# Query and key pieces in float32r on half of TensorE's rows, even and odd heads on opposite halves, row maxima three heads ahead

## The chip, the cores and the metric

The kernel runs on all 8 cores of one Trainium2 chip. Each core runs the same program on its own half image (4 images, top or bottom half; an odd core's image is flipped), and no core waits for another. The time of a run is device microseconds of the slowest core. Each core has five engines that work side by side and meet at semaphores: TensorE (PE, matrix products; its weight loads are listed as PEld), VectorE (DVE), ScalarE (ACT), GpSimd (POOL) and SyncE (SP, which here only issues transfers).

## The reference

Two layers on `x` of shape (4, 32, 64, 64). Layer 0 runs three attention blocks and then a 3x3 convolution; layer 1 is a convolution whose 3x3 weights are computed for each pixel. The change is in the attention. Cut to what matters:

```python
HEADS, SF, E, DH = 8, 4, 144, 18        # 3 blocks x 4 spans of 1024 pixels x 8 heads
for wr, br, wqkv, we, be in three_blocks:
    cols = unfold(t)                     # 288 rows (32 channels x 9 taps), 4096 pixels
    cols_n = layernorm_cols(cols, ln_g, ln_b)
    xr = einsum('bdn,ed->ben', cols_n, wr) + br
    q, k, v = split(xr.T @ wqkv.T)       # 144 each, 18 a head
    # spans of 1024 pixels; each pixel attends within its span
    attn = softmax(einsum('bhsnd,bhsmd->bhsnm', q, k) * DH ** -0.5)
    o = einsum('bhsnm,bhsmd->bhsnd', attn, v)
    t = fold(einsum('ben,fe->bfn', o, we) + be + cols)
x = x + (t0 + elu(conv3x3(t)))           # then layer 1
```

The scores can be large, so the row maximum is taken off before the exponential, and the products of `q` and `k` need more exactness than one bf16 product gives.

## The kernel before

A *head* in the program is one of 3 x 4 x 8 = 96 (block, span, head) triples, `STEPS`. Its 1024 x 1024 score matrix is worked off in 8 tiles of 128 rows, each in two halves of 512 columns. One tile is a *slot*; there are 768 slots, and every engine's program is one loop over them, `for slot in range(SLOTS)`, with `n, i = slot // 8, slot % 8`.

In each slot TensorE does, for head `n`:
- `p2` twice (L986 to L991): scores, transposed, of 128 keys against 512 queries into the bank `score[half]`. The negative row maximum rides along as extra rows of the operands, so the bank holds score minus maximum.
- `p1` twice (L978 to L984): the same product for head `n + AHEAD` (two heads on), only to find its row maxima, into one of the three banks of `two`.
- `pv` once (L993 to L1001): exponentials times values, four products on four column groups, 8 instructions since float32 takes two each.

The order of `p1` and `p2` alternates with slot and half (L1093 to L1099), and `pv` of slot `i - 2` stands between the two halves. ScalarE takes the exponential of each score bank (`exps`, L1262 to L1268), VectorE the maximum of each `two` bank (`row_max`, L1522 to L1525). With two score banks, `p2` waits for the exponential two before it (L988); with three banks `p1` waits for the third maximum before it (L981).

Each of `q` and `k` is cut in three bf16 pieces, high, middle and low; six products of pieces are kept, so 6 x 18 = 108 rows (`PROD`), and 3 rows for the maximum make 111 (`PROW`). The pieces are made by chunks of 512 pixels: VectorE scales (`scale`), ScalarE makes the high piece (`high_part`, L1240), VectorE the rest (`residue`, L1513), GpSimd (in the prologue ScalarE) the middle piece and GpSimd (for chunk 1 VectorE) the low one (`middle_part` L1800, `low_part` L482). They are stored to `qkp` in HBM (`store_part`), and `load_qk` (L552) reads each head's rows into the ring of four buffers `Q6`, `K6`, doubled and tripled as the six products need.

The maxima of a head are turned: `split_c` (L1527) makes three bf16 pieces in five small steps, `turn_c` (L1004) transposes them on TensorE through `aux[1]`, `take_c` copies, and `store_c` (L1270) sends them by a DMA of ScalarE's queue into the last rows of `Q6`. In before this happens for head `n + 1` while head `n` is worked off: the turn stands after slot 4 of its 8, and head `n + 1` starts only when `c_stored` says that they have landed (L1084).

Other work is put between the slots by tables. A chunk of 512 pixels (21 of the 24 are in the loop) has 32 slots from `CHUNK_SLOT` on: squares and high parts of the image on ScalarE in its slots 0 to 4, statistics in 4, an inverse square root of 13 VectorE steps in 5 to 11, the query and key products on TensorE in 9 to 16 (`qkv`, 128x128 weights), spread and rest in 12 and 18, values in 21 to 25 (`v_tokens`, 128x128 weights of float32r). `FOLD_SLOT` and `LOAD_SLOT` place the output projections (`fold`, 4 slots each), `WEIGHT_SLOTS` the weight products of the next block. All of these stand on TensorE after the second half of their slot.

Before the loop, in the prologue, the maxima of the first `AHEAD` heads are made by `p1` alone.

## Time and profile before

| | before |
|---|---|
| median of 3 runs | 1769.44 us (1765.18 to 1771.56) |
| the profiled execution, its own time | 1766.72 us |
| its span (slowest core, 7) | 1764.9 us |
| spans of the 8 cores | 1752.4 to 1764.9 us, granted clock 0.967 to 0.971 |
| PE busy | 1647.4 us, 93% |
| PEld busy | 672.0 us, 38% |
| DVE busy | 1295.9 us, 73% |
| ACT busy | 1069.0 us, 61% |
| POOL busy | 426.1 us, 24% |
| chain that ended last | PE 74%, DVE 8%, DMA 7%, SPq 4%, ACT 4% |

The span is from the first to the last instruction of a core; the run's own time is 1.8 us more. Busy is the time in which an engine had at least one instruction under way. A matmul's recorded length holds its latency, and consecutive ones overlap: what one costs in a row of them is the distance between two starts. A clock of 1.00 is 2.4 GHz, 0.50 is 1.2 GHz. The loop begins at about 110 us and row maxima end at about 1603 us.

### The profile page before, as it was taken

How to read it: one execution, taken by the hardware profiler on the slowest of the kernel's cores; microseconds unless marked ns; L12 is line 12 of the kernel's file. 1: busy time of each engine (PE TensorE's matmuls, PEld its weight loads, DVE VectorE, ACT ScalarE, POOL GpSimd, SP SyncE). 2: the span in 40 equal slices, each digit the busy share in tenths (PEclk: the TensorE clock that was granted, in tenths of full speed). 3: DMA queues.
4: the chain of work that ended last, by engine and by line, in shares of the span. 5: the costliest groups of instructions: out<-in, count | busy, mean ns of one | idle time of the engine just before them, and what ended most of it. 6: DMA issues, size and time to landing. Idle time of an engine off the chain costs nothing.

```text
span 1764.9 us, 36059 instructions; the slowest of 8 cores (1752.4 to 1764.9 us)
## 1 busy us (share of the span) xinstructions
PE 1647.4 (93%) x13350; PEld 672.0 (38%) x13350; DVE 1295.9 (73%) x2717; ACT 1069.0 (61%) x2046; POOL 426.1 (24%) x512
## 2 busy tenths in 40 slices
PE   4699999999999999999999999999999999998399
PEld 2533343334344334334333333433433342322166
DVE  4688877788688788788887687886888885873243
ACT  2347676676576676676776666676677764756010
POOL 3412212223323232221231332232123232210000
PEclk9879999999999999999999999999999999999689
DMA  3231123223323133122133242132222232123220
GB/s 110 82 93 47 54 73 98 63 75 113 101 74 114 51 86 120 41 76 74 52 115 95 67 125 73 56 116 66 73 67 72 74 113 85 52 83 73 56 69 5
DMA packets 111409, 138.21 MB, mean 78 GB/s; under 512 B 41570, under 2 KB 72922, under 8 KB 111105
## 3 DMA queue, kind: packets, MB, share of 16 engines
q1 hardware_dynamic: 108641, 135.31, 26.4%
q8 instruction: 106, 1.74, 0.4%
q10 hardware_dynamic: 2592, 0.59, 0.2%
q14 instruction: 70, 0.57, 0.1%
HBM read 102.00 MB, written 33.05 MB: 77 GB/s over the span
## 4 chain that ended last, share of the span: by engine, by line
PE 74%; DVE 8%; DMA 7%; SPq 4%; ACT 4%; issue 2%; POOL 0%; ACTq 0%; DVEq 0%
PE wsum L1000 19%; PE score L990 18%; PE two L983 17%; PE aux L973 4%; DVE mxs L1525 4%; PE aux L929 4%; PE aux L952 4%; PE score L1179 3%; DMA Q<-cT 3%; ACT Pt L1267 2%; DMA K<-qkp 1%; PE aux L939 1%; PE aux L901 1%; ACT squares L1304 1%; SPq L566 1%
## 5 line engine op out<-in xcount | busy, mean ns | idle before, releaser
L1525 DVE TENSOR_REDUCE mxs<-two 128x1 f32<-128x512 f32 x1536 | 1032.3, 686 | 307.8 <-PE two L983 298.8
L1267 ACT ACTIVATE Pt<-score 128x512 f32<-128x512 f32 x1536 | 886.9, 598 | 476.6 <-PE score L990 466.0
L990 PE MATMUL score<-Q,K 111*128 111x512 bf16 x1536 | 594.7, 388 | 34.0 <-DMA Q<-cT 17.4
L983 PE MATMUL two<-K,Q 108*128 108x512 bf16 x1536 | 584.5, 391 | 9.5 <-DVE mxs L1525 7.1
L1000 PE MATMUL wsum<-Pt,Vh 128*32 128x256 f32 x6144 | 475.3, 393 | 0.1
L990 PEld LDWEIGHTS score<-Q,K 111*128 111x128 bf16 x1536 | 149.6, 98 | 320.3 <-ACT Pt L1267 153.6
L1000 PEld LDWEIGHTS wsum<-Pt,Vh 128*32 128x32 f32 x6144 | 131.2, 108 | 299.8 <-issue 217.7
L983 PEld LDWEIGHTS two<-K,Q 108*128 108x128 bf16 x1536 | 152.8, 100 | 235.8 <-DVE mxs L1525 112.6
L1804 POOL CAST parts<-resid 128x512 bf16<-128x512 f32 (+1 forms) x63 | 31.8, 505 | 426.7 <-DVE resid L1518 426.6
L929 PE MATMUL aux<-x_split,w_split 128*128 128x512 f32 (+1 forms) x322 | 121.6, 477 | 1.2 <-POOL x_split L1747 1.2
L1788 POOL TENSOR_TENSOR OPc<-OPc,Rb 120x396 f32<-120x396 f32 (+2 forms) x66 | 65.4, 1029 | 152.2 <-DMA tq<-t_pad 152.2
L952 PE MATMUL aux<-w_split,x_split 128*128 128x144 f32 (+1 forms) x644 | 99.6, 296 | 0.0
L1747 POOL TENSOR_TENSOR x_split<-blocks,x_split 128x512 fp32r<-128x512 f32 (+1 forms) x72 | 85.8, 1192 | 39.0 <-ACT x_split L1311 36.1
L952 PEld LDWEIGHTS aux<-w_split,x_split 128*128 128x128 f32 (+1 forms) x644 | 86.5, 193 | 10.6 <-issue 0.6
L973 PE MATMUL aux<-OPc,wes 121*32 121x256 f32 (+3 forms) x1152 | 78.7, 408 | 4.5 <-DVE OPc L1690 4.5
L476 POOL TENSOR_TENSOR sums<-blocks 128x512 f32<-128x512 f32 x23 | 29.5, 1282 | 182.7 <-DMA blocks<-t_pad 182.7
L1770 POOL COPY Vh<-Vall 128x144 f32<-128x144 f32 x96 | 29.2, 306 | 172.8 <-PE wsum L1000 118.0
L929 PEld LDWEIGHTS aux<-x_split,w_split 128*128 128x128 f32 (+1 forms) x322 | 62.0, 199 | 23.1 <-issue 1.6
L486 POOL TENSOR_TENSOR parts<-resid,parts 128x512 bf16<-128x512 f32 (+1 forms) x69 | 63.2, 918 | 29.3 <-ACT parts L1252 24.2
L479 POOL TENSOR_TENSOR sums<-squares 128x512 f32<-128x512 f32 x23 | 29.1, 1267 | 150.5 <-ACT squares L1304 150.3
L1179 PE MATMUL score<-x_split,w_split 128*128 128x512 f32 (+1 forms) x224 | 55.1, 404 | 0.0
L1304 ACT ACTIVATE squares<-blocks 128x512 f32<-128x512 f32 (+1 forms) x72 | 44.6, 627 | 12.4 <-DMA blocks<-t_pad 12.4
(183 smaller groups left out, 1060.7 us busy)
## 6 DMA issues: line engine op xcount, KB each, us to landing
qkp<-parts SPq DMA_DIRECT2D x48, 384.0 KB, 3.0
Q<-qkp SPq DMA_DIRECT2D x96, 108.0 KB
K<-qkp SPq DMA_DIRECT2D x96, 108.0 KB
o_pad<-On SPq DMA_DIRECT2D x384, 20.6 KB
blocks<-t_pad SPq DMA_DIRECT2D x112, 65.8 KB, 2.3
blocks<-t_pad SPq DMA_DIRECT2D x56, 131.5 KB, 2.7
Q<-qkp SPq DMA_DIRECT2D x96, 72.0 KB
K<-qkp SPq DMA_DIRECT2D x96, 72.0 KB
```

The costliest lines, as they stand in the source:

```text
L486: eng.tensor_tensor(parts[:, t, 2, 0:n], resid[:, t * BANK:t * BANK + n], parts[:, t, 1, 0:n], ALU.subtract).then_inc(l_done, 1)
L929: last = mm(pair(g)[t][:, :], w[rows, a, t * P:(t + 1) * P], x_split[rows, g % 2, b, :], start=(m == 0), stop=(b == PARTS - 1))
L952: last = mm(pair(g)[j // 2][:, o:o + E], x_split[rows, g % 2, b, j * P:(j + 1) * P], w[rows, a, 2 * P:WV], start=(a + b == 0), stop=(b == ...
L973: last = mm(aux[0][32 * j:32 * j + 32, 0:high * IMG], wes[u][0:rows, m * C:m * C + C], OPc[0:rows, a, y:y + high, x:x + IMG], start=(m == ...
L983: mm(maxima_bank(e), Q6[0:PROD, b, i * P:(i + 1) * P], K6[0:PROD, b, half * BANK:(half + 1) * BANK], start=True, stop=True).then_inc(p1_re ...
L990: mm(score[half][:, :], K6[:, b, i * P:(i + 1) * P], Q6[:, b, half * BANK:(half + 1) * BANK], start=True, stop=True).then_inc(p2_ready, 1)
L1000: last = mm(wsum[32 * j:32 * j + 32, 0:QB], Vh[:, n % 2, i, :], Pt[:, i % 4, j * QB:(j + 1) * QB], start=(i == 0), stop=(i == KT - 1))
L1179: done = mm(bank, l1_split[rows, a, at:at + P], x_split[rows, c % 2, b, :], start=(a + b == 0), stop=(b == PARTS - 1))
L1267: act.activation(Pt[:, i % 4, half * BANK:(half + 1) * BANK], score[half][:, :], ACT.Exp, scale=SCALE).then_inc(exp_done, 1)
L1525: dve.tensor_reduce(mxs[:, n % 2, half, i:i + 1], maxima_bank(e), AX_X, ALU.max).then_inc(max_done, 1)
L1747: ch.link(pool.tensor_tensor(flat_rows(x_split[rows, g % 2, low, :]), block(g, k, rows=rows), flat_rows(x_split[rows, g % 2, 2 * k, :]), A ...
L1788: op = pool.tensor_tensor(OPc[0:NR + ODD, a, lo:hi, at], OPc[0:NR + ODD, a, lo:hi, at], Rb[:, a, lo:hi, at], ALU.mult)
```

## The change

`q` and `k` are cut in two pieces of float32r in place of three of bf16; three products of pieces are kept (high x high, low x high, high x low), 3 x 18 = 54 rows, and two rows for the maximum make 56. `Q6` and `K6` hold float32r, head `n` on partitions 0 to 63 if `n` is even and 64 to 127 if odd, in a ring of three for each parity (six heads). The operands stand on 64 rows of the array, position 0 or 64, so `p1` of head `n + 3` and `p2` of head `n` always use opposite halves. The low piece is one VectorE instruction; the middle piece is gone from GpSimd and ScalarE. Maxima are made three heads ahead, split in three steps in place of five, and turned two heads ahead, by a float32r product with an identity. The tables are shifted, mostly by 8 slots. Shared buffers (`late_img`, `sums` in `imgA`) make room in SBUF.

```diff
-PROD = 6 * DH
-PROW = PROD + 3
+PROD = 3 * DH
+PROW = PROD + 2
+HALF = P // 2
-AHEAD = 2
-RING = 4
+AHEAD = 3
+TURN_LEAD = 2
+RING = 3
+LOADS = 2 * RING
-CHUNK_SLOT = (178, 202, 234, 266, 298, 330, 362, 394)
+CHUNK_SLOT = (170, 194, 226, 258, 290, 322, 354, 386)
-FOLD_SLOT = (165, 177, 229, 293)
-LOAD_SLOT = (142, 170, 206, 270)
+FOLD_SLOT = (157, 171, 221, 285)
+LOAD_SLOT = (142, 162, 206, 270)
...
-        Q6 = sb("Q6", [PROW, RING, SPAN], BF16)
-        K6 = sb("K6", [PROW, RING, SPAN], BF16)
+        Q6 = sb("Q6", [P, RING, SPAN], F32R)
+        K6 = sb("K6", [P, RING, SPAN], F32R)
...
+        def operand(n, last):
+
+            at = HALF * (n % 2)
+            return slice(at, at + last), n // 2 % RING
...
-                need(sp, p2_ready, 2 * KT * (n - RING + 1))
+                need(sp, p2_ready, 2 * KT * (n - LOADS + 1))
...
-                for part, n_parts in ((0, 3), (1, 2), (2, 1)):
...
+                for dst, src in ((Q6[two_parts, b, :], q.rearrange("a r n -> r a n")),
+                                 (K6[two_parts, b, :], kk[0].unsqueeze(1).to_broadcast([DH, 2, SPAN])),
+                                 (Q6[one_part, b, :], q[0]), (K6[one_part, b, :], kk[1])):
+                    sp.dma_start(dst.bitcast(F32), src).then_inc(qk_in[n % LOADS], 16)
...
-                b = n % RING
-                mm(maxima_bank(e), Q6[0:PROD, b, i * P:(i + 1) * P],
-                   K6[0:PROD, b, half * BANK:(half + 1) * BANK], start=True, stop=True).then_inc(p1_ready, 1)
+                rows, b = operand(n, PROD)
+                mm(maxima_bank(e), Q6[rows, b, i * P:(i + 1) * P],
+                   K6[rows, b, half * BANK:(half + 1) * BANK], start=True, stop=True).then_inc(p1_ready, 1)
...
-                pe.wait_ge(c_step, 5 * (n + 1))
+                pe.wait_ge(c_step, 3 * (n + 1))
-                pe.transpose(turned, cparts[:, n % 2, :, :].rearrange("p a k -> p (a k)"),
-                             identb[:, :]).then_inc(tr_ready, 1)
+                mm(turned, cparts[:, n % 2, :, :].rearrange("p a k -> p (a k)"), identr[:, :],
+                   start=True, stop=True).then_inc(tr_ready, 1)
...
-            def residue(g, t):
+            def low_part(g, t):
...
-                dve.scalar_tensor_tensor(out=resid[:, t * BANK:t * BANK + n], in0=qn[:, t * BANK:t * BANK + n], scalar=cq[g // CHUNKS][:, t:t + 1],
-                                         in1=parts[:, t, 0, 0:n], op0=ALU.add,
-                                         op1=ALU.subtract).then_inc(r_ready, 1)
+                dve.scalar_tensor_tensor(out=qk_part(t, 1), in0=qn[:, t * BANK:t * BANK + n],
+                                         scalar=cq[g // CHUNKS][:, t:t + 1], in1=qk_part(t, 0).bitcast(F32),
+                                         op0=ALU.add, op1=ALU.subtract).then_inc(l_done, 1)
...
-            def middle_part(g, t):
-
-                pool.wait_ge(r_ready, 3 * g + t + 1)
-                n = WIDE[t]
-                pool.tensor_copy(parts[:, t, 1, 0:n], resid[:, t * BANK:t * BANK + n]).then_inc(m_done, 1)
```

TensorE's program just ahead of the loop and at its start: the maxima ahead (`two`), the turns (`identb` or `identr`), then the first scores. Before:

```order
L983 MATMUL two<-K,Q 128x512 x18
L1008 MATMUL aux<-identb,cparts 128x128
L983 MATMUL two<-K,Q 128x512 x8
L990 MATMUL score<-Q,K 128x512
L983 MATMUL two<-K,Q 128x512 x2
```

and now:

```order
L979 MATMUL two<-K,Q 128x512 x18
L1004 MATMUL aux<-identr,cparts 128x128
L979 MATMUL two<-K,Q 128x512 x16
L1004 MATMUL aux<-identr,cparts 128x128
L979 MATMUL two<-K,Q 128x512 x8
L986 MATMUL score<-Q,K 128x512
L979 MATMUL two<-K,Q 128x512 x2
```

One more head's 16 products for maxima and one more turn stand ahead of the first score.

TensorE's program in the slots of a chunk's query and key products (`x_split` by `w_split`, 128 rows), as the change has them; before has the same sequence, with the line numbers 4 to 5 higher and `identb`:

```order
L996 MATMUL wsum<-Pt,Vh 32x256 x8
L986 MATMUL score<-Q,K 128x512
L979 MATMUL two<-K,Q 128x512
L925 MATMUL aux<-x_split,w_split 128x512 x2
L986 MATMUL score<-Q,K 128x512
L979 MATMUL two<-K,Q 128x512
L996 MATMUL wsum<-Pt,Vh 32x256 x4
L979 MATMUL two<-K,Q 128x512
L986 MATMUL score<-Q,K 128x512
L1004 MATMUL aux<-identr,cparts 128x128
L925 MATMUL aux<-x_split,w_split 128x512 x2
```

Nothing has moved here; but `two` and `score` products now use 64 rows and the `aux` ones all 128, and the run of four between two `wsum` groups is cut in two pairs by an `aux` group.

GpSimd's program in a chunk's slots, the parts of queries and keys between the copies of values. Before:

```order
L1770 COPY Vh<-Vall 128x8x18
L1804 CAST parts<-resid 128x512
L486 TENSOR_TENSOR parts<-resid,parts 128x512
L1804 CAST parts<-resid 128x128
L486 TENSOR_TENSOR parts<-resid,parts 128x128
L1770 COPY Vh<-Vall 128x8x18
```

and now:

```order
L1743 COPY Vh<-Vall 128x8x18
L469 TENSOR_TENSOR imgA<-blocks 128x512
L470 TENSOR_TENSOR imgA<-imgA,blocks 32x512
```

The casts and subtractions are gone from GpSimd; its sums and image parts stay.

## Rows read from the trace of the kernel before

**Rows 1.** The page's costliest groups: busy us, mean ns | idle before, releaser.
```profile
L1525 DVE TENSOR_REDUCE mxs<-two 128x1 f32<-128x512 f32 x1536 | 1032.3, 686 | 307.8 <-PE two L983 298.8
L1267 ACT ACTIVATE Pt<-score 128x512 f32<-128x512 f32 x1536 | 886.9, 598 | 476.6 <-PE score L990 466.0
L990 PE MATMUL score<-Q,K 111*128 111x512 bf16 x1536 | 594.7, 388 | 34.0 <-DMA Q<-cT 17.4
```

**Rows 2.** Windows, the loop and the prologue's maxima: busy by engine, clock, DMA.
```profile
core 7: us, PE busy (x) PEld busy (x) DVE busy (x) ACT busy (x) POOL busy (x), PEclk, DMA share, GB/s
110.00:1600.00 1490.00, 1454.12 (x12222) 562.61 (x12222) 1169.53 (x2514) 1004.54 (x1926) 388.57 (x471) 0.99 0.27 80
89.00:110.00 21.00, 19.31 (x60) 4.48 (x60) 20.49 (x40) 3.54 (x8) 3.19 (x5) 0.54 0.42 112
```

**Rows 3.** Timeline of PE, a slot with nothing added: start, us.
```profile
643.51 0.64 PE L1000 MATMUL wsum<-Pt,Vh 128*32 128x256 f32 x8
644.08 0.39 PE L983 MATMUL two<-K,Q 108*128 108x512 bf16 x1
644.30 0.38 PE L990 MATMUL score<-Q,K 111*128 111x512 bf16 x1
...
644.74 0.38 PE L990 MATMUL score<-Q,K 111*128 111x512 bf16 x1
645.05 0.42 PE L1000 MATMUL wsum<-Pt,Vh 128*32 128x256 f32 x4
```

**Rows 4.** Timeline of PE, a slot with three aux products.
```profile
609.77 0.64 PE L1000 MATMUL wsum<-Pt,Vh 128*32 128x256 f32 x8
...
610.57 0.38 PE L983 MATMUL two<-K,Q 108*128 108x512 bf16 x1
610.60 1.05 PE L929 MATMUL aux<-x_split,w_split 128*128 128x512 f32 x3
...
612.02 0.42 PE L1000 MATMUL wsum<-Pt,Vh 128*32 128x256 f32 x4
```

**Rows 5.** Weight loads by form, whole span.
```profile
L983 PEld LDWEIGHTS two<-K,Q 108*128 108x128 bf16 x1536 | 152.8, 100 | 235.8 <-DVE mxs L1525 112.6 <-issue 82.0
L952 PEld LDWEIGHTS aux<-w_split,x_split 128*128 128x128 f32 x552 | 76.5, 193 | 10.6 <-issue 0.6
```

**Rows 6.** Timeline of PEld, products on fewer rows or columns: start, us.
```profile
624.79 0.38 PEld L939 LDWEIGHTS aux<-blocks,w_rest 128*32 128x32 f32 x16 [0.27 <-issue]
625.36 0.15 PEld L939 LDWEIGHTS aux<-blocks,w_rest 32*32 32x32 f32 x8 [0.20 <-issue]
625.71 0.30 PEld L908 LDWEIGHTS aux<-ident_s,guess 128*128 128x128 f32 x2 [0.20 <-issue]
...
628.02 0.16 PEld L1000 LDWEIGHTS wsum<-Pt,Vh 128*32 128x32 f32 x8 [0.43 <-issue]
```

**Rows 7.** Chain of waits, 592 to 632 us: start, us, what.
```profile
593.75 0.57 PE wsum L1000 x8
...
597.16 0.57 PE wsum L1000 x8
...
630.75 0.74 PE aux L952 x7
```

**Rows 8.** Timeline of DVE, slots with the inverse root: a slot apart.
```profile
602.21 0.68 DVE L1525 TENSOR_REDUCE mxs<-two 128x1 f32<-128x512 f32 x1
...
603.89 0.68 DVE L1525 TENSOR_REDUCE mxs<-two 128x1 f32<-128x512 f32 x1
```

**Rows 9.** Timeline of PE in the last heads, where no maxima are made.
```profile
1613.32 0.61 PE L990 MATMUL score<-Q,K 111*128 111x512 bf16 x2
...
1614.43 0.85 PE L990 MATMUL score<-Q,K 111*128 111x512 bf16 x2
...
1615.78 0.39 PE L990 MATMUL score<-Q,K 111*128 111x512 bf16 x1
```

**Rows 10.** Timeline of DVE in the prologue: ten maxima in a row.
```profile
96.14 6.06 DVE L1525 TENSOR_REDUCE mxs<-two 128x1 f32<-128x512 f32 x10
```

200 lines of the change are left out of this document (81 added, 119 removed).

## The prediction

> **What bounds the kernel now.** I read the groups of instructions first [rows 1], then windows [rows 2], then timelines of single slots [rows 3, 4, 6, 8, 9] and the chain [rows 7].
>
> The groups show VectorE's maxima and ScalarE's exponentials busy longest, but both also idle for long, VectorE 307.8 us until a `two` product of TensorE, ScalarE 476.6 us until a `score` product [rows 1]. Over the loop TensorE is busy 1454 of 1490 us at a clock of 0.99, VectorE 1170, ScalarE 1005 [rows 2]. So TensorE sets the pace; the reader should see that everybody's releaser is PE.
>
> In a slot with nothing added the distance from one `wsum` group to the next is 645.05 - 643.51 = 1.54 us [rows 3]. It parts into 0.57 from the group to the first of the four 512-column products, three steps of 0.22 between them, and 0.31 from the fourth to the next group. The last is 0.09 more than a step: the array changes from whole to four column groups. A slot with three `aux` products takes 2.25 us [rows 4]; three steps of 0.22 make 0.66, so the rest is 1.59, and `aux` products among whole-array bf16 ones cost 0.05 beyond themselves.
>
> Where others set the pace: in slots with a square or a high part on ScalarE two slots take 597.16 - 593.75 = 3.41, 1.70 each [rows 7]; in slots with two steps of the inverse root VectorE takes 603.89 - 602.21 = 1.68 [rows 8]. And without any `p1` the starts of the score pairs are 1.11 and 1.35 apart, mean 1.23 [rows 9]: that is the circle score, exponential, next score in two banks, with `pv` between, and the change leaves it.
>
> **The change part by part.**
>
> *Pairs on opposite halves.* `p1` of head n + 3 and `p2` of head n need different rows of the array. The trace has no two products on different row groups at once, so I bound it: from below by the four column groups of `wsum`, which do run side by side (8 instructions of 256 columns in one group of 0.57), from above by no overlap (a rival below). I take overlap, since it is the nearest row: four 512-column products then take two steps of 0.22, not four.
>
> *Weight loads.* A float32r load of 128 columns is recorded at 193 ns where the bf16 one is 100 [rows 5]. Seven products of 144 columns behind such loads take 0.74 us, 0.106 each [rows 7], though 144 columns at 0.22 per 512 are 0.06: the load sets that distance. It is hidden behind a 512-column product (0.22) but not behind a pause. Two loads into opposite halves: one after another they are 0.106 apart; the four column groups of `wsum` load 8 times in 0.16 of which one is about 0.1 [rows 6], so about 0.02 apart. I take 0.02 and keep 0.106 for the range.
>
> *Changes of shape.* The rest products show what a change of rows alone costs: two sets of 128-column products on 128 rows take 625.36 - 624.79 = 0.57, one set on 32 rows 625.71 - 625.36 = 0.35 [rows 6]. With s for a set and d for the change, 2s + d = 0.57 and s + d = 0.35, so s = 0.22 and d = 0.13; of it some 0.03 is the small load, 0.10 the change. Before, `p1`, `p2`, `aux` and the turn were all whole-array; now each `aux` or turn product is fenced by two changes, and the load behind each is uncovered. From below the cost of such a change is nothing (rival 1).
>
> The Trainium skill, TensorEngine Tiling, section Key Properties, says that changing the tiling mode, not just the tile, drains TensorE; 64 rows to 128 is such a change, position 0 to 64 is not. The trace agrees for 128 to 32 rows (0.13), and has none for 64. By the rule the 312 slots below with `aux` or turn lose; without it they gain like the rest.
>
> Now by kinds of slot, counted from the tables of the change (768 in all):
> - Nothing added, 238. New length: 0.57, then load 0.11, two steps 0.22, offset 0.02, change 0.09: 1.23, and the circle of rows 9 is 1.23 too. Two limits that meet seldom reach either, so 1.27: -0.27 each, -64 us.
> - ScalarE's extra work, 51: 1.70 now; that circle with a half microsecond more in it. I take -0.10: -5 us.
> - Inverse root alone, 82: VectorE's 1.68 stays, the maxima are the same; its split loses two small steps a head, under 0.1 each. 0 us.
> - `aux` on 128 rows, 265: 0.57 + pair (0.11 + 0.22 + 0.02 = 0.35) + 0.10 + load 0.11 + aux + 0.10 + pair 0.35 + 0.09 = 1.67 + aux, against 1.59 + aux: +0.08, +21 us.
> - Turn alone, 47: 1.67 + 0.06 = 1.73 against 1.54 + 0.06 and no change of shape, 1.60: +0.13, +6 us.
> - `aux` on column groups (folds, statistics), 62: changes were there already. Pairs save 0.09 each against 0.44, the longer step stays: -0.22, -14 us.
> - Last 23 without maxima: 0.
>
> *Maxima three ahead.* A third head of 16 maxima stands in the prologue: ten take 6.06 [rows 10], so 16 take 9.7 us, VectorE alone (the clock of 0.54 there [rows 2] does not matter, a product at half clock still fits in 0.6). In return 8 slots of the loop have no `p1`: 8 x (1.54 - 1.23) = 2.5. Net +7 us.
>
> *Turn two heads ahead.* TensorE waited 17.4 us of its idle time for the maxima's DMA [rows 1]; those rows now have a whole head, over 10 us, to land. -17 us. What is late next there are the `Q`, `K` loads; they are issued two heads later relative to a ring of six in place of four, so they have more room, not less.
>
> *Pieces.* GpSimd's casts and low parts go; it is idle most of the time. VectorE's one low part stands where its residue stood, at the same shape: 0. In the prologue one link less, which I count as nothing. Loads of a head are 4 transfers in place of 6 with the same bytes (54 rows of 4 KB for 108 of 2 KB), stores a third more: DMA is busy 0.27 in the loop [rows 2], which hides both; if it did not, the waits for `K` would grow by some us.
>
> Sum: -64 - 5 + 21 + 6 - 14 + 7 - 17 = -66. Against the profiled execution's own 1766.7 that is 1701; the median before is 1769.4, 2.7 more, within the spread of its three runs. I predict 1701.
>
> With loads one after another (0.106 offset) a plain slot is 1.31 (-55 us), an `aux` slot gains nothing from its pairs: 0.44 each, 1.85 + aux in all (+69 us), turns +14, column groups -4: with -5 + 7 - 17 the sum is +9, that is 1776. Below, a change of shape at half its price (0.05 less, twice a slot, in 312 slots) takes 31 off, and plain slots at the circle's 1.23 another 10: 1660. So this case has a range of its own, 1655 to 1776.
>
> **The rivals.**
>
> 1. *Changes of shape between 64 and 128 rows are free.* Then `aux`, turn and column-group slots gain as plain ones: -0.27 x (238 + 265 + 47 + 62) = -165, and -5 + 7 - 17: -180, 1587 us. For it: bf16 and float32r products on the whole array follow each other at 0.05 [rows 4]. Against it: 0.13 for 128 to 32 rows [rows 6]. VectorE then is near its own limit (1170 busy in a loop of 1310), which keeps it from going lower.
>
> 2. *The halves don't overlap.* The price: a plain slot is 0.57 + 0.11 + 4 x 0.22 + 0.09 = 1.65 (+26 us in 238), an `aux` slot 0.57 + 2 x (0.11 + 0.44) + 0.31 + 0.09 = 2.07 (+0.48, +127), turns +22, column groups +0.15 (+9), with -10 for the rest: +174, 1941 us. It decides at TensorE between two `wsum` groups, and the whole is slower already when over a quarter of the overlap is missing (66 of the 240 us between the cases). For it: no row shows row groups side by side, and `p1`, `p2` each wait at the head of one queue, so a late maximum also holds back the score. Against it: the column groups overlap.
> The Trainium skill, TensorE: Matmul & The Clock Gate, Part 3, has products on distinct row groups start about 4 ns apart, and four of 32 rows run 3.07 times as fast; that speaks against this rival, and no row of before shows it.
>
> 3. *The clock falls.* TensorE ran at 0.54 while it only fed VectorE [rows 2]. In the 82 slots where VectorE's 1.68 stays, TensorE's work shrinks to 1.23; at half clock it would be some 2.2: 82 x 0.5 = +41, and as much again if plain slots follow now and then: 1740 to 1790. Against it: through the loop the clock stood at 0.99 with far more done than in that prologue.
>
> **How the numbers follow.** First case 0.54, rival 1 0.25, rival 2 0.14, rival 3 0.07. Faster means under 1764 and slower over 1775, 0.3% being about what a measurement of this kernel can tell from no change. The first case is faster in 0.46, same in 0.04, slower in 0.04 (its upper end, with coupling losses on top); rival 1 is faster; rival 2 slower; of rival 3 0.02 faster, 0.02 same, 0.03 slower. Faster 0.73, same 0.06, slower 0.21. The range 1580 to 1790 holds the first case with its bounds, rival 1 and rival 3, and leaves out rival 2 and, with some 0.05, a gain beyond rival 1.
>
> **What would show it.** `wsum` to `wsum` in a plain slot: 1.27 right, 1.54 or more means no overlap. The starts of `two` and `score` pairs: 0.02 apart (side by side), 0.11 (loads in turn), 0.22 (none). The distance from a `score` or `two` product to an `aux` product and back: 0.3 or more with the change of shape, 0.22 without. Slots with the inverse root still at 1.68. No wait of TensorE for `Q<-cT`. First score some 7 to 10 us later than 110. Granted clock near 0.99 in the loop. The forecast is wrong if the pairs don't overlap, or if 265 `aux` slots get shorter rather than a little longer.

## The result, and the profile after

The change makes the kernel slower: 1801.99 us at the median of four runs (1797.99 to 1834.94), a ratio of 1.018 to the kernel before with the 95% interval 1.0124 to 1.0236, some 32 us. The prediction had 1701, a range up to 1790, and a chance of 0.21 on slower: wrong in sign, and outside the range. A repeat of the same kernel (below) gave 1.0211, interval 1.0183 to 1.0238. In some executions of any kernel the cores of one die run long at a lower clock than the others; ratios and intervals leave those out.

| | before | after | repeat of after |
|---|---|---|---|
| profiled execution, its own time | 1766.72 | 1834.94 | 1796.28 |
| spans of the 8 cores | 1752.4 to 1764.9 | 1762.3 to 1833.1 | 1752.1 to 1794.5 |
| granted clock of the cores | 0.967 to 0.971 | 0.895 to 0.951 | 0.928 to 0.956 |
| PE / DVE / ACT / POOL busy, slowest core | 1647 / 1296 / 1069 / 426 | 1708 / 1277 / 1072 / 338 | 1671 / 1276 / 1071 / 339 |

The profiled execution after is the longest of its four; four of its cores stood at a clock of 0.81 for some 160 us in the middle (0 and 1 from 741, 2 and 3 from 992), and for shorter stretches elsewhere. So where lengths matter I read its undisturbed core 6, and cores of the repeat.

Spans and clocks of cores, after (columns named in the first line):

```profile
core: us from the first to the last instruction, mean granted TensorE clock
core 0: 1833.1 us, clock 0.895
...
core 6: 1762.3 us, clock 0.951
core 7: 1780.4 us, clock 0.939
```

The table of cores is the first surprise. Before, the eight stood together; now they spread over 71 us (42 in the repeat), nearly in the order of their clocks. The slowest sets the time.

The costliest groups after, columns as in [rows 1]:

```profile
L1514 DVE TENSOR_REDUCE mxs<-two 128x1 f32<-128x512 f32 x1536 | 1021.9, 685 | 360.7 <-PE two L979 353.7
L1258 ACT ACTIVATE Pt<-score 128x512 f32<-128x512 f32 x1536 | 891.1, 598 | 513.1 <-PE score L986 501.6
L986 PE MATMUL score<-Q,K 56*128 56x512 f32 x1536 | 746.0, 514 | 37.5 <-ACT Pt L1258 27.1
...
L986 PEld LDWEIGHTS score<-Q,K 56*128 56x128 f32 x1536 | 291.7, 195 | 336.2 <-ACT Pt L1258 182.2
```

A load takes 195 ns where bf16 had 100 [rows 5], as forecast; VectorE and ScalarE wait for TensorE longer than before [rows 1], and what TensorE's `score` products wait for first is now `Pt`, not `Q<-cT`.

The loop as windows [rows 2], core 0 and core 6 of after, then core 1 of the repeat with the loop's start by itself:

```profile
110.00:1600.00 1490.00, 1442.50 (x11820) 660.15 (x11820) 1126.16 (x2269) 982.46 (x1872) 293.77 (x333) 0.92 0.28 81
...
110.00:1600.00 1490.00, 1435.78 (x12246) 657.28 (x12246) 1150.61 (x2318) 1015.90 (x1936) 302.97 (x345) 0.97 0.29 83
```

```profile
110.00:230.00 120.00, 118.22 (x880) 56.81 (x881) 92.47 (x195) 77.84 (x148) 18.20 (x20) 0.88 0.14 45
...
230.00:1600.00 1370.00, 1319.94 (x11414) 600.70 (x11412) 1064.77 (x2123) 943.08 (x1794) 284.06 (x325) 0.99 0.29 87
```

TensorE is still busy nearly all of the loop, yet core 0 got through fewer instructions in it than core 6: the difference is the clock, 0.92 against 0.97 (0.99 before). Even the good core of the repeat had only 0.88 in the first 120 us.

**Plain slot** [rows 3], after, core 6, PE's timeline (start, us): the pairs stand side by side.

```profile
676.99 0.64 PE L996 MATMUL wsum<-Pt,Vh 128*32 128x256 f32 x8
677.56 0.50 PE L986 MATMUL score<-Q,K 56*128 56x512 f32 x1
677.57 0.77 PE L979 MATMUL two<-K,Q 54*128 54x512 f32 x2
677.90 0.44 PE L986 MATMUL score<-Q,K 56*128 56x512 f32 x1
678.27 0.64 PE L996 MATMUL wsum<-Pt,Vh 128*32 128x256 f32 x8
```

`score` and `two` begin 0.01 apart, and the slot takes 678.27 - 676.99 = 1.28 where [rows 3] had 1.54. This one slot is at the forecast's 1.27; most take more, as told below.

**Slot with `aux` products** [rows 4], same core and view:

```profile
669.31 0.50 PE L986 MATMUL score<-Q,K 56*128 56x512 f32 x1
669.31 0.50 PE L979 MATMUL two<-K,Q 54*128 54x512 f32 x1
669.74 0.73 PE L925 MATMUL aux<-x_split,w_split 128*128 128x512 f32 x2
670.40 0.50 PE L986 MATMUL score<-Q,K 56*128 56x512 f32 x1
...
670.74 0.38 PE L986 MATMUL score<-Q,K 56*128 56x512 f32 x1
```

From a pair to an `aux` product it is 0.43, from a pair to a pair of the same shape 0.34. The difference of 0.09 is the change of shape, near the 0.10 worked out from [rows 6]. The Trainium skill, TensorEngine Tiling, section Key Properties, says that a change of tiling mode drains TensorE while a change of tile alone does not; the trace agrees for 64 rows against 128 with these 0.09.

### The profile page after: what moved, and what is told of

Read it like the earlier page. It is cut to its first block, busy times and chain, and to the rows that moved or that the text cites. A ratio compares the mean times of both kernels' runs of the same rounds, so it can differ in the third digit from the quotient of the medians.

```text
span 1833.1 us, 35432 instructions; the slowest of 8 cores (1762.3 to 1833.1 us)
## 1 busy us (share of the span) xinstructions
PE 1707.6 (93%) x13350; PEld 802.3 (44%) x13350; DVE 1277.1 (70%) x2522; ACT 1072.3 (58%) x2037; POOL 338.0 (18%) x381
## 3 DMA queue, kind: packets, MB, share of 16 engines
q8 instruction: 106, 1.74, 0.4%
## 4 chain that ended last, share of the span: by engine, by line
PE 78%; DVE 8%; ACT 4%; DMA 4%; issue 3%; SPq 2%; POOL 0%; ACTq 0%; DVEq 0%; POOLq 0%
PE wsum L996 21%; PE score L986 17%; PE two L979 15%; PE aux L925 6%; PE aux L948 5%; DVE mxs L1514 4%; PE aux L969 4%; PE score L1175 3%; ACT Pt L1258 2%; PE aux L897 1%; DMA t_pad<-tnew 1%; PE aux L935 1%; PE aux L1004 1%; SPq L453 1%; ACT late_img L1296 1%
## 5 line engine op out<-in xcount | busy, mean ns | idle before, releaser
L986 PE MATMUL score<-Q,K 56*128 56x512 f32 x1536 | 746.0, 514 | 37.5 <-ACT Pt L1258 27.1
L979 PE MATMUL two<-K,Q 54*128 54x512 f32 x1536 | 725.5, 510 | 14.4 <-DVE mxs L1514 13.5
L996 PE MATMUL wsum<-Pt,Vh 128*32 128x256 f32 x6144 | 508.4, 417 | 0.0
L986 PEld LDWEIGHTS score<-Q,K 56*128 56x128 f32 x1536 | 291.7, 195 | 336.2 <-ACT Pt L1258 182.2
L979 PEld LDWEIGHTS two<-K,Q 54*128 54x128 f32 x1536 | 286.5, 195 | 222.8 <-DVE mxs L1514 136.0
L469 POOL TENSOR_TENSOR imgA<-blocks 128x512 f32<-128x512 f32 x23 | 29.6, 1289 | 213.5 <-DMA blocks<-t_pad 213.4
L472 POOL TENSOR_TENSOR imgA<-late_img 128x512 f32<-128x512 f32 x23 | 29.3, 1274 | 179.6 <-ACT late_img L1296 179.5
L1296 ACT ACTIVATE late_img<-blocks 128x512 f32<-128x512 f32 (+1 forms) x72 | 44.7, 629 | 29.4 <-DMA blocks<-t_pad 29.4
L969 PEld LDWEIGHTS aux<-OPc,wes 121*32 121x32 f32 (+1 forms) x1152 | 34.0, 115 | 44.4 <-issue 17.5
L1507 DVE SCALAR_TENSOR_TENSOR parts<-qn,cq,parts 128x512 fp32r<-128x512 f32 (+1 forms) x72 | 50.9, 709 | 1.3 <-ACT parts L1241 1.1
```

Of the source, the lines that this page charges most:

```text
L969: last = mm(aux[0][32 * j:32 * j + 32, 0:high * IMG], wes[u][0:rows, m * C:m * C + C], OPc[0:rows, a, y:y + high, x:x + IMG], start=(m == ...
L979: mm(maxima_bank(e), Q6[rows, b, i * P:(i + 1) * P], K6[rows, b, half * BANK:(half + 1) * BANK], start=True, stop=True).then_inc(p1_ready, 1)
L986: mm(score[half][:, :], K6[rows, b, i * P:(i + 1) * P], Q6[rows, b, half * BANK:(half + 1) * BANK], start=True, stop=True).then_inc(p2_rea ...
L996: last = mm(wsum[32 * j:32 * j + 32, 0:QB], Vh[:, n % 2, i, :], Pt[:, i % 4, j * QB:(j + 1) * QB], start=(i == 0), stop=(i == KT - 1))
L1296: act.activation(flat_rows(squares[rows, k, :]), block(g, k), ACT.Square).then_inc(square_done, 1)
```

## Where the 32 us are

Head by head the profiles can be laid over each other, with a core whose clock was soon back: the time at which ScalarE takes a head's output, after minus before (core 7 of before against core 1 of the repeat):

| head | 0 | 8 | 12 | 20 | 24 | 48 | 52 | 56 | 80 | 95 |
|---|---|---|---|---|---|---|---|---|---|---|
| us | +9.9 | +17.1 | +6.4 | +4.3 | +10.8 | +3.4 | +0.5 | +6.4 | -4.0 | -12.7 |

Four things are in this row: a late start (+10), a rise of 7 up to head 8 that is gone again by head 12 (the schedule alone, below, has it too: +16 to +18, then +5 to +8), a slow gain (0.3 us a head from 24 to 48, 0.4 from 56 to 80), and two steps up of 6 us where a block ends (20 to 24, 52 to 56). On core 7 of the repeat, whose clock from 110 to 230 us was 0.74, head 8 stands at +30.6 and head 95 at +25.7.

To part schedule and clock I fitted the span of each core against its mean granted clock, for each kernel by itself. In the repeat of after (32 spans) this gives 14.0 us less for each 0.01 more, with r = -0.97; the other kernels that take 1760 to 1840 us give 12 to 17. By its own line each is then read off at 0.968, the mean before:

| kernel | mean clock | mean span | span at 0.968 |
|---|---|---|---|
| before | 0.968 | 1760 | 1760 |
| before with the change's schedule only | 0.964 | 1771 | 1765 |
| after | 0.937 | 1780 | 1736 |

So the change is worth -24 us at an equal clock (+5 of it the schedule, -29 the halves and the two pieces). The lower mean clock costs 0.031 x 1400 = +44. The slowest of eight cores stood 9 us above the mean before and stands 21 to 22 above it in the repeat (15 in the first measurement): +12. Sum +32, which is what was measured. The slope is a fit over these runs, not a law: 0.968 lies above all clocks of after, and a stall lengthens a span and lowers its clock at once, so a part of the 44 can be waits. As a cross-check, 0.031 less over 1780 us is some 110 us at the lower of the two levels (1.2 for 2.4 GHz), in which 44 us of work was lost.

Where the clock is lost shows in windows over all eight cores. Each number is the clock missing from 1.00 times the length of the stretch, the mean of the cores, in us:

| stretch, us | before | schedule only | repeat of after |
|---|---|---|---|
| 0 to 110 | 18.6 | 19.7 | 19.0 |
| 110 to 160 | 2.0 | 5.6 | 14.9 |
| 160 to 460 | 1.5 | 3.0 | 15.0 |
| the two block ends, 460 to 510 and 960 to 1010 | 3.1 | 9.1 | 11.1 |
| the rest of the loop, to 1600 | 6.2 | 5.3 | 15.8 |
| behind 1600 | 23.0 | 20.8 | 33.4 |

The loss at the block ends comes mostly with the schedule, the rest with the halves and pieces. In the last row but one it falls nearly all between 1410 and 1600 (14.7).

## The experiments

### The pieces by themselves

`e1`: loops on TensorE put between prologue and loop of after, nothing else running.

```diff
+            for i in range(160):
+                mm(b[i % 2], whole_w[:, (i % 4) * P:(i % 4 + 1) * P], whole_x, start=True, stop=True)
...
+            for i in range(100):
+                mm(b[0], cut(left, low, i), right[low, 0:BANK], start=True, stop=True)
+                mm(b[1], cut(left, high, i), right[high, 0:BANK], start=True, stop=True)
...
+                mm(b[0], cut(whole_w, slice(0, P), i), whole_x, start=True, stop=True)
```

> The changed kernel with a measuring stretch of some 300 us on TensorE between prologue and loop: 160 float32r products of 128 rows, 120 bf16 of 108, 120 float32r of 54 on one half, 100 pairs of them on both halves, 120 bf16 of 54 on one half, 100 such pairs, 60 times a pair and one product of 128 rows, 40 times two pairs and a group like wsum, 40 times four bf16 products of 108 rows and such a group; all products have 512 columns and nobody waits for them. Theory A (a load is hidden behind a product of the whole array, not behind one of the same half): at full clock whole-array products are 0.22 apart, products on one half 0.32 to 0.34 in float32r, pairs 0.34 apart; and the clock is 1.00 through the whole-array stretches and 0.50 through those on one half. Rival B (the 0.34 in the loop are waits for the exponential): 0.22 apart on one half and for pairs, and the clock is 1.00 throughout, since TensorE never pauses.

Measured, core 7, PE's timeline:

```profile
155.45 26.08 PE L1098 MATMUL score<-x_split,w_split 108*128 108x512 bf16 x120
181.45 27.04 PE L1100 MATMUL score<-K,Q 54*128 54x512 f32 x118
...
215.81 0.39 PE L1102 MATMUL score<-K,Q 54*128 54x512 f32 x1
215.83 0.39 PE L1103 MATMUL score<-K,Q 54*128 54x512 f32 x1
216.04 0.39 PE L1102 MATMUL score<-K,Q 54*128 54x512 f32 x1
...
299.55 0.50 PE L1111 MATMUL score<-K,Q 54*128 54x512 f32 x1
299.98 0.50 PE L1112 MATMUL score<-x_split,w_split 128*128 128x512 f32 x1
300.41 0.49 PE L1110 MATMUL score<-K,Q 54*128 54x512 f32 x1
```

A bf16 product takes 26.08 / 120 = 0.217, a float32r one on one half 27.04 / 118 = 0.23, a pair 216.04 - 215.81 = 0.23. A pair and a whole-array product in turn take 300.41 - 299.55 = 0.86, against 2 x 0.22 = 0.44 for the same work without changes of shape. Two pairs and a `wsum` group took 1.23, four bf16 products and a group 1.54: the prediction's 1.23 and [rows 3]. Theory A was wrong on loads, on one half as for pairs: the load is hidden behind a 512-column product there too. The Trainium skill, TensorE: Matmul & The Clock Gate, Part 3, has in its list of what overlaps that a load overlaps a running product only where the row groups differ; the 0.23 on one half, with loads of 0.195, does not agree, and the measurement decides. Theory A was wrong on the clock too: it was 1.00 on all cores from 139 to 420 us, on one half (27 us) as for a pair and a whole-array product in turn (52 us). The arithmetic of the slots stands. When the loop began right after it, the clock fell again (0.62 from 440 to 460 us).

### The repeat, and the schedule alone

`e12`: after, unchanged.

> The changed kernel itself once more, on the same chip as the two others. Either theory: 1798 to 1806, with a mean clock of 0.92 to 0.94; if the clock is what varies, cores with a clock 0.01 lower are some 12 to 15 us longer.

1808.0 us (1796.28 to 1835.96), 1.0211 [1.0183, 1.0238]. The loss is real, and so is the spread of cores.

`e11`: before, with only the change's schedule (and the second fold's loads at slot 163, the place tried in `e8` below).

```diff
-AHEAD = 2
-RING = 4
+AHEAD = 3
+TURN_LEAD = 2
+RING = 5
...
-CHUNK_SLOT = (178, 202, 234, 266, 298, 330, 362, 394)
+CHUNK_SLOT = (170, 194, 226, 258, 290, 322, 354, 386)
```

> The kernel before (three bf16 pieces, whole array, no halves) with the change's schedule alone: maxima three heads ahead, a ring of five heads, turns two heads ahead, and the change's tables of slots, with the second fold's loads at slot 163. Theory A (the time of the changed kernel comes from the clock, which whole-array products hold): the clock stays at 0.96 to 0.97, the wait for the turned maxima is gone, a third head in the prologue costs 7 us, and the time is 1755 to 1772. Rival B (the schedule, with its shifted tables and longer prologue, is what costs in the changed kernel): 1785 to 1805 at an unchanged clock.

1778.93 us, 1.0057 [1.004, 1.0073], a little above what the first theory allowed, at a mean clock of 0.964. So neither the schedule nor the longer prologue loses the clock that after loses. On core 4 its first output is +8.7 late, and at the block boundaries it rises by 9 (head 20 at +6.5, 24 at +15.3; 5 to 11 on the others). ScalarE's waits from 430 to 520 us tell why; total, times, longest, in after (core 6), then TensorE's:

```profile
ACT late_img L1296 <- DMA blocks<-t_pad: 8.6, 1, 8.6
...
PE score L986 <- ACT Pt L1258: 8.9, 3, 8.5
```

The first square of the new block stands in ScalarE's row behind the load of the image, which can't begin before the last fold is stored. Before, this wait was 1.5 and TensorE waited 2.9 there for `Q<-cT`. The schedule alone has the wait as well, 10.0 us on its slowest core. It begins the block's first chunk eight slots sooner (`CHUNK_SLOT`) and its squares with it: the turn's wait went, and the image's came.

In the same wait the clock falls. The second boundary, after, core 6, in windows (columns as in [rows 2]):

```profile
964.00:968.00 4.00, 0.00 (x0) 0.00 (x0) 0.00 (x0) 0.00 (x0) 4.00 (x5) 0.63 0.67 104
968.00:972.00 4.00, 0.49 (x2) 0.29 (x2) 0.00 (x0) 1.66 (x4) 1.70 (x3) 0.50 0.65 184
```

TensorE stands still here (its wait for `Pt` is 9.8 us), and the clock is at 0.50 from about 965 to 975.

`e8`: after with the loads of a block's second fold issued one slot later, behind the store of the first fold; the image load still stands behind them. `e2`: that fold three slots later and its loads four, so that the image load stands ahead of them.

```diff
-LOAD_SLOT = (142, 162, 206, 270)
+LOAD_SLOT = (142, 163, 206, 270)
```

> The changed kernel with the loads of a block's second fold issued at slot 163 in place of 162, which puts them behind the store of the first fold. The image load still stands behind them. Theory A (the 8 us in which ScalarE waits for the image come from the store landing late among those 13 transfers): the store lands in 2 to 3 us, the wait falls to 3 us or less, and the time by some 10 us to 1788 to 1796. Rival B (the image loads themselves are late behind those transfers): the wait stays at 8 us and the time within 5 us of 1802.

1808.05 us (1792.84 to 1829.41), 1.0109 [0.9953, 1.0266]; the wait is still 8.7, as rival B had it. So the store's place among those transfers is not what holds the image load.

```diff
-FOLD_SLOT = (157, 171, 221, 285)
-LOAD_SLOT = (142, 162, 206, 270)
+FOLD_SLOT = (157, 174, 221, 285)
+LOAD_SLOT = (142, 166, 206, 270)
```

> The changed kernel with the second fold of a block loaded at slot 166 and begun at 174 (162 and 171 in the change), so that its 13 transfers are issued behind the store of the first fold and the image load, not ahead of them. Theory A (in the change ScalarE's first square of chunk 3 waits 8 us for an image load that stands behind those transfers, and TensorE waits for ScalarE): that wait falls under 3 us at both block boundaries, and the time is 10 to 17 us below the changed kernel's 1802: 1785 to 1792. Rival B (the transfers are late wherever they stand, or the fold itself then comes late): the stall only moves, time 1798 to 1808.

1836.59 us, 1.032 [1.0298, 1.0343]: above both theories. Groups of this kernel, columns as in [rows 1]:

```profile
L1761 POOL TENSOR_TENSOR OPc<-OPc,Rb 120x396 f32<-120x396 f32 (+2 forms) x66 | 67.7, 1061 | 269.0 <-DMA tq<-t_pad 269.0
L969 PE MATMUL aux<-OPc,wes 121*32 121x256 f32 (+3 forms) x1152 | 87.0, 442 | 28.2 <-POOL OPc L1761 23.4
```

Now TensorE waits 23.4 us for the fold's operand from GpSimd (it waited 7.7 in all on that line after): the stall moved to the fold and grew. Neither table takes the boundary's 6 us back.

### What holds the clock down

The granted clock of PE from 110 to 150 us, in windows of 20 (columns as in [rows 2]): before (core 7), the schedule alone (core 7), the repeat of after (core 0).

```profile
110.00:130.00 20.00, 19.83 (x137) 8.22 (x136) 14.94 (x33) 12.71 (x25) 2.45 (x2) 0.89 0.28 81
130.00:150.00 20.00, 18.89 (x155) 6.04 (x153) 18.67 (x47) 15.77 (x30) 7.16 (x8) 1.00 0.12 34
```

```profile
110.00:130.00 20.00, 18.84 (x85) 7.09 (x85) 16.04 (x35) 8.63 (x15) 1.58 (x2) 0.66 0.16 44
130.00:150.00 20.00, 19.18 (x155) 7.13 (x154) 17.91 (x45) 14.18 (x27) 6.00 (x7) 1.00 0.09 28
```

```profile
110.00:130.00 20.00, 19.99 (x79) 11.80 (x77) 10.59 (x21) 8.62 (x15) 2.83 (x3) 0.50 0.00 0
130.00:150.00 20.00, 20.00 (x120) 7.88 (x118) 14.57 (x34) 11.85 (x23) 3.92 (x4) 0.57 0.09 26
```

All three leave the prologue's maxima at 0.50 to 0.59. The first score begins at 108 to 111 us in before, at 112 to 115 in the repeat of after, at 117 to 119 with the schedule alone. Before is back at full speed 2 to 6 us later, the schedule alone 2 to 5. The repeat takes 22 to 34 us, until 134 to 147 us of the span (two cores of the first profile until 161 and 164), though PE shows no pause (19.99 of 20 us). Its first head lasts 24.3 us where before's lasts 16.2. The prediction had said that the prologue's clock "does not matter".

`e3`: one extra 128-row product behind each of the last 32 maxima products of the prologue, to raise the clock before the loop. `e7`: one ahead of each score product of the first two heads.

```diff
+                        if n:
+                            mm(score[half][:, :], w_split[:, 0:P], x_split[:, 0, 0, :], start=True, stop=True)
```

> The changed kernel with one more product of 128 rows and 512 columns (into a score bank that nobody reads) behind each of the 32 maxima products of the second and third head in the prologue. Theory A (TensorE stays at half clock from 80 to 140 us because it does little there): the clock reaches 1.00 before the first score, the first heads run 10 us shorter, time 1785 to 1795. Rival B (what TensorE does in the prologue has no bearing on the clock): the products at half clock, 0.43 each behind one of 0.43, take the place of VectorE's 0.61, so the prologue grows by 32 x 0.3 = 10 us, and the time is 1810 or more.

1832.15 us, 1.0339 [1.0293, 1.0386]. The first score came at 138 to 140 us, 26 later than in the repeat and not 10, and the clock was 0.50 throughout; it came back at 151 to 168.

```diff
+                if n < 2:
+                    mm(score[half][:, :], w_split[:, 0:P], x_split[:, 0, 0, :], start=True, stop=True)
```

> The changed kernel with one more whole-array product of 512 columns, whose result nobody reads, ahead of each score product of the first two heads (32 products). Theory A (after the prologue the clock stays low until TensorE has used more of its array): the clock reaches 1.00 within 15 us of the first score on every core, the clock lost in the first 240 us of the loop falls from 40 us on the average core to 15, and with 10 us for the added products the time is 10 to 20 us below the changed kernel's: 1780 to 1792. Rival B (what the array does in those slots has no bearing): 32 x 0.4 = 13 us and half clock besides: 1815 to 1830.

1835.54 us in its fastest run (median 1939.51, longest 1970.94), 5 above rival B. In the profile of that run the clock came back at 171 and 177 us on two cores and at 184 to 209 on the others. Rival B held in `e3`, and nearly in `e7`. A row of each, core 0, first `e3`, then `e7`:

```profile
110.00:145.00 35.00, 34.80 (x64) 15.81 (x63) 18.25 (x33) 5.58 (x9) 0.00 (x0) 0.50 0.00 0
```

```profile
110.00:150.00 40.00, 40.00 (x121) 19.27 (x120) 16.12 (x30) 12.83 (x23) 5.19 (x5) 0.50 0.02 7
```

More work of more rows, and the clock comes back later, not sooner, where before it did so at once with four whole-array products a slot. What differs from before is the mixture: each extra product stands between half-array ones.

`e9`: five streams after the prologue, each behind 250 products of four columns, after which the clock stands at 0.50.

```diff
+            for i in range(250):
+                mm(b[0][:, 0:4], cut(whole_w, slice(0, P), i), whole_x[:, 0:4], start=True, stop=True)
+            for i in range(160):
+                mm(b[0], cut(left, low, i), right[low, 0:BANK], start=True, stop=True)
...
+            for i in range(50):
+                for _ in range(2):
+                    mm(b[0], cut(left, low, i), right[low, 0:BANK], start=True, stop=True)
+                    mm(b[1], cut(left, high, i), right[high, 0:BANK], start=True, stop=True)
+                groups(i)
```

> The changed kernel with another measuring stretch on TensorE between prologue and loop. Five streams that nobody waits for, each behind 250 products of only 4 columns (a lull, to bring the clock down): 160 float32r products of 54 rows on one half; 50 times four bf16 products of 54 rows and a group like wsum; 50 times two float32r pairs and a group; 60 times a pair and a whole-array product; 50 times four bf16 products of 108 rows and a group. Theory A (how many rows are used is what raises the clock): each lull ends at 0.50; the clock comes back within 15 us in the last stream, and not at all, or tens of us later, in the first three. Rival B (changes of shape keep the clock down, used rows do not matter): it comes back at once in the first stream, and late in the third and fourth. Rival C (the clock only falls for waits at semaphores, which none of the five has): it is 1.00 throughout.

Core 7, one window inside each stream, in the order float32r on one half; four bf16 products on that half and a `wsum`-like group; two pairs and a group; a pair and a whole-array product; four bf16 products of 108 rows and a group:

```profile
165.00:229.00 64.00, 64.00 (x151) 48.90 (x150) 0.00 (x0) 0.00 (x0) 0.00 (x0) 0.50 0.00 0
287.00:427.00 140.00, 140.00 (x596) 30.82 (x597) 0.00 (x0) 0.00 (x0) 0.00 (x0) 0.50 0.00 1
486.00:543.00 57.00, 57.00 (x558) 21.05 (x560) 0.00 (x0) 0.00 (x0) 0.00 (x0) 1.00 0.00 1
597.00:682.00 85.00, 85.00 (x177) 33.55 (x177) 0.00 (x0) 0.00 (x0) 0.00 (x0) 0.50 0.00 0
741.00:813.00 72.00, 72.00 (x563) 21.77 (x556) 0.00 (x0) 0.00 (x0) 0.00 (x0) 1.00 0.00 1
```

This is the clearest table of the study. TensorE is busy in every microsecond of all five. All five began at 0.50, and the first, second and fourth stayed there on all eight cores. Only the third and the fifth bring the clock back; the cores differ in when (two pairs: 5 us after the stream's start on core 7, some 17 to 20 on cores 3 and 4). No single theory of the three on record names all five rightly. The second and the fifth stream differ in the rows of their four products, 54 against 108 (and in the data): with 54 the clock stays down. The fourth has pairs and whole-array products in turn, and it stays down as well, though the pairs of the third bring it back; whether the changes of shape or something else in that mixture does it, these streams do not part. And `e1` had two of the losing streams at 1.00, one half for 27 us and pairs in turn with whole-array products for 52: there they held a clock that they found, here they did not bring back one that was gone. After has both kinds at its start: a prologue whose maxima come from one half at a time, and then `aux` products between pairs.

`e6`: before with only rows 0 to 53 of its operands used in both products; the other rows are left out of scores and maxima, and the exponential's scale is 1e-6 of its own so that it stays finite.

```diff
-                mm(score[half][:, :], K6[:, b, i * P:(i + 1) * P],
+                mm(score[half][:, :], K6[0:54, b, i * P:(i + 1) * P],
```

> The kernel before with only rows 0 to 53 of its 108 and 111 used in the products for maxima and scores (bf16, one half of the array; the other pieces and the maximum are left out, and the exponential scales by a millionth so that it stays finite). Theory A (products that use half the rows, not float32r or the tables, lose the clock): the mean clock falls from 0.97 to 0.65 to 0.75, in stretches of 0.50 with TensorE busy throughout, and the time is over 2300. Rival B (float32r loads are what costs): the clock stays above 0.95, and the time is 1770 to 1850, only the changes of shape being added.

2163.6 us in its fastest run (the other two took 2369.14 and 2380.29). Core 0 of it, a window of the loop:

```profile
250.00:450.00 200.00, 200.00 (x832) 61.07 (x830) 89.38 (x192) 73.62 (x138) 19.02 (x26) 0.50 0.14 44
```

Instruction for instruction this is the kernel before, and it takes some 390 us more, with the cores at 0.79 to 0.87. Laid out by slots (as under "Fewer changes of shape" below), 32 slots at full clock take 62.4 us for 60.1 before, which over 768 slots is some 55 us; so the changes of shape that come with 54 rows are in it, and the rest is the clock. That the scaled exponentials, all near 1, bear on the clock is not tested.

`e4` and `e5`: after with maxima two heads ahead and turns one, four places in the ring. In `e4` the two products of a slot use the same half, in `e5` opposite ones.

```diff
-AHEAD = 3
-TURN_LEAD = 2
-RING = 3
+AHEAD = 2
+TURN_LEAD = 1
+RING = 2
+def place(n):
+    return n % 2, n // 2 % 2
```

> The changed kernel with maxima two heads ahead, turns one head ahead, a ring of four heads, even heads on partitions 0-63 and odd on 64-127: so the products for maxima (head n + 2) and for scores (head n) always use the same half of the array. Theory A (the opposite halves give a true overlap, and a load into a half is not hidden behind that half's product, so products on one half are 0.34 apart): four products take 1.36 in place of 0.68, each plain slot is some 0.6 longer, and the time is 2100 to 2250. Rival B (the overlap is worth little, as the loop waits for ScalarE and VectorE anyway): within 50 us of the kernel with opposite halves.

2752.41 us (2674.74 to 2847.44), above both theories, since the clock adds to what the missing overlap costs. Core 3, the loop's first 490 us:

```profile
110.00:600.00 490.00, 490.00 (x1982) 229.38 (x1981) 203.59 (x405) 176.32 (x331) 38.05 (x43) 0.50 0.12 38
```

> As the kernel with maxima two heads ahead and the same half, but with heads n and n + 2 on opposite halves (heads 0 and 1 on partitions 0-63, 2 and 3 on 64-127, and so on). It differs from the changed kernel only in how far ahead maxima and turns are. Theory A (the third head ahead costs 6 to 9 us in the prologue, and most of the wait for the turned maxima is at the block boundaries): 1790 to 1805. Rival B (turning two heads ahead is worth the 17 us that TensorE waited before): 1810 to 1820.

1839.48 us, 1.0388 [1.0288, 1.0487], outside both theories: the waits for the turned maxima are back (`Q<-cT`, 17.7 us on core 0), and the clock is 0.92 here too. Opposite halves are thus worth over 800 us, but only in part by overlap: at full clock 32 slots take 69.4 us in `e4` and 58.8 in `e5`, some 250 us over the loop, and the rest is the clock.

`e10`: after with what stood in the loop's first slots moved: values of chunk 2 to slots 6 and 7, chunk 3 eight slots later, weights from slot 37 (and the second fold's loads at 163, as in `e8`).

```diff
+BEGIN[LEAD] += 8
-VALUE_SLOTS = (2, 3)
+VALUE_SLOTS = (6, 7)
-WEIGHT_SLOTS = (30, 32, 34, 36, 62, 64, 66, 68)
+WEIGHT_SLOTS = (37, 38, 40, 41, 62, 64, 66, 68)
```

> The changed kernel with the first slots of the loop freed: the value products of chunk 2 at slots 6 and 7 in place of 2 and 3, chunk 3 begun at slot 10 in place of 2, the first weight products at slots 37 to 41 in place of 30 to 36, and the second fold's loads at slot 163. Theory A (small 144-column products right behind the prologue keep the clock at half): the clock returns before 120 us as in the kernel before, and the time is 10 to 15 us under the changed kernel's. Rival B (the half-array pairs cannot raise the clock whatever stands between them): the clock returns no sooner than 139 us and the time is within 6 us of the changed kernel's.

1812.07 us, 1.0229 [1.0198, 1.0261]. The clock is back at 119 to 126 us on six of eight cores (134 to 147 in the repeat), and the first output is +3 late on core 5 and not +10. Yet the slowest core is as slow: it loses as much later (mean clock 0.938, like after's 0.937). The start is one of the places where the clock is lost, not the only one.

### Fewer changes of shape

`e13`: after, with all `aux` work issued right behind the first half's `wsum`, so that the two pairs of a slot stand together and each slot has one change less in and out of 64 rows.

```diff
-                for g, q in active(slot):
-                    if q == STATS_AT:
-                        stats(g, aux[1])
...
+                    if half == 0:
...
+                        for g, q in active(slot):
+                            if q == STATS_AT:
+                                stats(g, aux[1])
```

> The changed kernel with all aux work of a slot (folds, statistics, turns, query, key and value products, weights) issued on TensorE right behind the wsum groups of the first half of the slot, in place of the slot's end. The pair of the second half and the first pair of the next slot are then neighbours, and each aux group costs one change of shape and uncovered load less (0.43 + 0.43 around a whole-array product against 0.22). Theory A (changes of shape between pairs and aux products eat the gain and keep the clock from returning): some 0.2 us less in 300 slots, -60 us at an equal clock, and a mean clock of 0.95 or more: 1700 to 1755. Rival B (ScalarE and VectorE set the pace there, so that TensorE only waits longer): 1785 to 1805, and clocks of 0.93 to 0.94.

1767.7 us over 12 runs (1759.12 to 1779.52), 0.9971 [0.9935, 1.0006]: 34 to 40 us less than after, level with before. `e15` is the same edit on before.

> The same move in the kernel before, whose products for scores and maxima use the whole array. Theory A (the move acts through changes of shape): no such change is saved there, within 8 us of 1769, clock 0.967 to 0.971. Rival B (the place of the aux products in the slot matters by itself, since it changes who waits for whom): 15 us or more in either direction.

1806.14 us, 1.022 [1.018, 1.026]: +37. So the move takes 37 us there (the second theory; I take it that the work arrives at once and holds up the next score) and gives 34 to 40 here. At the equal clock of 0.968 it is +30 there (1760 to 1790) and -24 here (1736 to 1712): the fences around `aux` groups, which only after has, make a difference of some 54 us.

The slots say the same. From the first product of a slot to that of the next, the median over the chunks and cores at full clock, summed over a chunk's 32 slots: 60.1 us before, 59.4 after, 59.0 in `e13`, 61.8 in `e15`. The means are 63.3, 62.1, 61.2 and 64.6. By the medians the move is -0.4 and +1.7 a chunk, which is 50 us of difference over the loop. The clock did not come back with the move (0.941). The time, below theory B and above theory A, was named by neither.

`e14`: `e10` and `e13` together.

> The same move in the kernel whose first slots are freed (values of chunk 2 at slots 6 and 7, chunk 3 from slot 10). Theory A: as the move alone, and on every core the clock is back within 15 us of the first score, 5 to 10 us less again: 1695 to 1750. Rival B: 1785 to 1810.

1776.81 us, 1.0043 [1.002, 1.0065], at a clock of 0.938: the two don't add.

In `e13` the slot behind a run of `aux` slots grew, from 1.37 to 1.95, since the other engines' part of that work now came late for it. `e16`: `e13` with ScalarE's chunk work half a slot later; `e17`: VectorE's moved too; `e18`: as `e17`, but only for the work from the chunk's slot 12 on.

```diff
-                for g, q in active(slot):
+                for g, q in active(slot - 1):
+                    if q < 2:
+                        square(g, q + 1)
...
+                        for step in range(2 * (q - 5), min(2 * (q - 5) + 2, 13)):
+                            if half == 0 and 5 <= q < 12:
+                                inverse_std(g, step, aux[1])
```

> The kernel with the moved aux products, and ScalarE's extra work for the chunks (squares, high parts, copies of rstd, rtok and values) half a slot later, behind the first exponential of the next slot. Theory A (the score behind a run of aux slots waits for that extra work): the slots of 1.9 us fall to 1.5, some 4 of them in each of 21 chunks, so 20 to 35 us less than the moved kernel's 1768: 1733 to 1748. Rival B (these slots wait for VectorE's maxima as well, or the extra work only gets into the way half a slot later): 1760 to 1775.

1781.54 us, 1.0057 [1.0035, 1.0079]: above both theories.

> As the kernel before this one, with VectorE's steps of the inverse root, scalings and low parts also behind the first maximum of a slot. Theory A (VectorE, at 1.37 us a slot for two maxima, is the next to be waited for, and its extra steps stand between neighbouring maxima): another 5 to 15 us less: 1720 to 1740. Rival B (VectorE has slack there): within 4 us of the kernel with ScalarE's work moved alone.

1777.29 us (1763.12 to 1807.21), 1.0014 [0.9986, 1.0042]: 4 us below `e16`, as the rival had it. An `aux` slot of this kernel, core 0:

```profile
659.07 0.74 PE L925 MATMUL aux<-x_split,w_split 128*128 128x512 f32 x2
659.74 0.50 PE L979 MATMUL two<-K,Q 54*128 54x512 f32 x1
...
660.40 0.64 PE L996 MATMUL wsum<-Pt,Vh 128*32 128x256 f32 x8
660.97 0.74 PE L925 MATMUL aux<-x_split,w_split 128*128 128x512 f32 x2
```

That is 660.97 - 659.07 = 1.90 from group to group, where such a slot took 2.09 in after, and the slots behind the runs are back at 1.37 to 1.46. But others got longer (slot 4, 2.66 for 2.00, the image's high parts late), so that a chunk at full clock takes 58.1 us, in `e16` too, and the clock is lower, 0.927 and 0.922.

> As the kernel with both moves of extra work, but ScalarE's squares and high parts of the image stay where the changed kernel has them; only its work from slot 12 of a chunk on, and VectorE's, stands behind the first exponential (maximum) of the next slot. Theory A (what is saved in the slots reaches the end): slots 8 to 10 of a chunk at 6.1 us in place of 8.3, 21 times, about 35 us less than the 1777 before it: 1735 to 1752, the clock at 0.93 to 0.94. Rival B (a shorter stream loses as much through a lower clock): 1760 to 1775, with a mean clock under 0.93.

1800.21 us, 1.0161 [1.0107, 1.0215], at 0.922: slower than `e13` and above both theories, with the low clock that the rival had named. The spans at 0.968 are 1710 (`e16`), 1693 (`e17`), 1715 (`e18`), 1712 in `e13`.

A leaner stream does not lower the clock by itself: `e13` is leaner than after and stands at 0.941 for 0.937, `e17` is leaner than `e16` at a higher clock, and `e18` is no leaner than `e13` (59.1 us a chunk for 59.0). What the three have in common is one place, slots 8 to 10 of a chunk. There TensorE stands idle for 0.87 us in slots 8 and 9 together (0.15 in slot 9 of `e13`, 0.72 in after), and slot 9 alone has 25.4, 19.3 and 19.9 us of lost clock in `e16`, `e17` and `e18`, summed over the 21 chunks as in the table above, where `e13` has 2.1 and the repeat of after 3.6. The three slots take 6.7 us at full clock and 8.1 to 8.5, once 10.1, where the clock falls in them, on core 0 of `e17` in 10 of 21 chunks. Why 0.87 us of idling so often comes with a fall and 0.72 mostly does not, no run shows. No version beats both kernels; `e13` is the best with the new pieces, and can't be told from before.

## Why the prediction failed, by its own steps

- **Pairs on opposite halves overlap: right.** 0.01 apart, 0.23 a pair. Rival 2 (no overlap) is excluded.
- **The change of shape costs 0.10 and a bare load 0.11: right.** `aux` slots on 128 rows went from 2.46, 2.25 and 2.01 to 2.52, 2.32 and 2.10, +0.06 to +0.09 where +0.08 was forecast. Rival 1 is excluded. Statistics slots gained 0.22 (forecast 0.22 for folds and statistics), turn slots lost 0.07 (forecast 0.13). The four inverse-root slots came out even (5.87 to 5.92 together, forecast 0), but not by VectorE's 1.68: three of them, at 1.55 before, went to 1.47, 1.34 and 1.37, and the fourth, slot 8 below, lost all that again.
- **Plain slots at 1.27: mis-sized.** Some reach 1.27 or 1.28, most take 1.34 to 1.37, so -0.2 and not -0.27: some 16 us less over 238. The step weighed TensorE against the circle of [rows 9] and left out VectorE, whose two maxima take 2 x 0.686 = 1.37 [rows 1]. The third limit was in the first row quoted.
- **A kind of slot was missing.** The third tile of a head has no `wsum` group in it (the output is being taken). Where ScalarE has extra work, the four products now end sooner than it can free the second bank. In the chunk's slot 8 the length went from 1.22 to 1.74, in slot 24 from 1.61 to 2.21, while slots 0 and 16 stayed (0.95 to 0.94, 1.58 to 1.56). Core 1 of the repeat, all engines (start, us, idle before and releaser):

```profile
813.06 0.60 ACT L1258 ACTIVATE Pt<-score 128x512 f32<-128x512 f32 x1 [0.32 <-PE score L986]
...
813.55 0.65 ACT L1249 ACTIVATE Vall<-aux,rtok 128x144 f32<-128x144 f32 x2
...
813.71 0.49 PE L986 MATMUL score<-Q,K 56*128 56x512 f32 x1 [0.18 <-ACT Pt L1258]
```

  The score waits for the exponential before it, and with it the pair and everything behind. With slot 21 (2.29 to 2.70) that is some 1.5 us a chunk, 32 us over 21 chunks. The steady part thus came to -15 to -25 in place of -56: the 32 slots of a chunk fell by 0.7 in their medians and 1.2 in their means, times 21.
- **Prologue +7: the number came near, by luck.** The third head's maxima did take their 10 us (10.1, mean of the repeat's cores). But the first maxima product came at 79.6 us and not at 86.8, and so the first score only 3.5 us later than before. "In the prologue one link less, which I count as nothing" was worth some 6 us: with the schedule alone, and three bf16 pieces, that first product came at 85.6 and the first score 8.8 later. The first output is +10 all the same, since the first head ran at half clock.
- **Turn two heads ahead, -17: wrong.** The wait for `Q<-cT` went. But "what is late next" was sought among the loads of `Q` and `K`; it was the image load of the next block, for which ScalarE waits, since the chunk's start had moved with the turns: +6 us at each of two boundaries in after, 5 to 11 in the schedule alone. -17 and twice +6 make some -5.
- **Sum at equal clock: -24 for -66.** The sign of this part was right. The terms above, measured, come to -19 to -29: -15 to -25, +1 for the prologue (3.5 less the forecast's 2.5), -5 for the turn.
- **Clock: wrong, and it decided.** The sum has no term for the clock. Rival 3 had a chance of 0.07 and looked in the wrong place: in the inverse-root slots, behind VectorE. The clock stayed down with TensorE busy at the start (0.3 us idle from 110 to 160 us, mean of the repeat's cores), fell in a true wait at the block ends (8.5 us idle in each window, 2.8 before), and was lost again between 1410 and 1600 and behind the loop. "The clock of 0.54 there does not matter" was the sentence that failed: what mattered was not what the low clock costs in the prologue but how long it lasts after it. Cost +44 by the fit, and +12 for the spread of the cores, since the slowest counts.

What stays open: which property of a stream the clock follows (54 rows in place of 108 leave it down, by `e6` and `e9`; for changes of shape there is only the fourth stream, which differs in more than that), why cores running the same program get it back at different times, and what makes it fall between 160 and 460 us and from 1410 on. That `e3` and `e7` failed because they alternated shapes is argued from `e9`'s fourth stream, not shown on its own.

## What to carry to other kernels

Two half-array products side by side are as fast as forecast, but each group of another shape between them costs a change on both sides, so count these changes; and count the clock as a term of the sum: ask of a change not only whether TensorE stays busy but whether it uses fewer rows, and look at the granted clock of each core, above all behind a stretch that has already lost it. For a slot's length, write down the limit of every engine before taking the highest of two. And where a lead is moved, follow all that is tied to the same table; the next thing late was a transfer in a queue that the edit did not name.

## What the hardware did that I had not expected

- A stream that keeps TensorE busy without a pause stays at 1.2 GHz for as long as it was run: 68 us for float32r on one half, 140 us for bf16 on one half with a column-group set, 86 us for pairs in turn with whole-array products (`e9`). Two pairs and a column-group set bring 2.4 GHz back. Yet 27 us of the first and 52 us of the last, begun at 2.4 GHz, stayed at it (`e1`).
- The same kernel before with 54 rows in place of 108 and 111 takes 2164 us at the least for 1769.
- A 195 ns load is hidden behind a 512-column product on the same half (0.23 a product).
- A wait of 9.8 us went with a clock of 0.50 for some 10 us; in slots 8 and 9 of a chunk of `e17`, 0.87 us or more of idling in all came with such a fall in 10 of 21 chunks.
- Eight cores of one program, with no common work, spread from 0.895 to 0.951 in mean clock, and 71 us in span (0.928 to 0.956 and 42 us in the repeat); before they were within 0.004 and 13 us.
